# Layer 2 of a four-layer graph network reads its edge products in four transfers a step instead of one

### What does this kernel compute?

```python
def _L2_gnn_ref(h, edge_index, e, w1, b1, w2, b2, wg, bg, wu, bu):
    src, dst = (edge_index[0], edge_index[1])
    msg_in = jnp.concatenate([h[src], h[dst], e], axis=-1)       # 128 + 128 + 64 wide
    messages = jax.nn.silu(msg_in @ w1 + b1) @ w2 + b2
    gates = jax.nn.sigmoid(msg_in @ wg + bg)
    messages = messages * gates
    agg = jax.ops.segment_sum(messages, dst, num_segments=n)
    agg = agg / jnp.maximum(deg, 1.0)[:, None]
    return jax.nn.silu(jnp.concatenate([h, agg], axis=-1) @ wu + bu)
```

### What does the change do?

The read of a quad becomes four transfers of 128 KB, one per item, where one of 512 KB stood. In each of the 128 partitions the 4 KB that lay together in DRAM become four pieces of 1 KB. The first two begin, as before, after `add_done`. The third and the fourth wait for `acc_done` as well: for the accumulation of index 1 (the L1342 right behind L1447 in the step before) and of index 2 (the L1342 right behind L1434 in the step before). L1434 waits until all four have landed.

```diff
@@ load_products, on SyncE
                 def body(q, k, live):
-                    if live(2):
-                        held(sp, ph["add_done"], q - 1)
-                    sp.dma_start(E2[:, k % 2, :, :].rearrange("p j f -> p (j f)"),
-                                 e_pre[bass.ds(q, 1) if not isinstance(q, int) else slice(q, q + 1), :, :, :].rearrange("o p j f -> p (o j f)")).then_inc(e_back[k % 2], 16)
+                    of = e_pre[bass.ds(q, 1) if not isinstance(q, int) else slice(q, q + 1), :, :, :]
+                    for j in range(4):
+                        if live(2) and j == 0:
+                            held(sp, ph["add_done"], q - 1)
+                        if live(5) and j >= 2:
+                            held(sp, ph["acc_done"], 4 * q - 20 + j)
+                        sp.dma_start(E2[:, k % 2, j, :], of[:, :, j, :].rearrange("o p f -> p (o f)")).then_inc(e_back[k % 2], 16)
@@ edges2, on VectorE
                     def with_products(q, k):
-                        dve.wait_ge(e_back[k % 2], landed(16, 2, q, k, 0))
+                        dve.wait_ge(e_back[k % 2], landed(64, 2, q, k, 0))
```

### What did one profiled run look like?

How to read it: one execution, slowest core, us unless ns; L and a number is a source line. 1 busy time by engine, 2 the same in 40 slices (tenths; PEclk the granted TensorE clock), 3 DMA queues, 4 the chain that set the end, 5 groups by cost and what they waited for, 6 DMA issues and landing times. The chain is left out here.

```text
span 5590.1 us, 110632 instructions
## 1 busy us (share of the span) xinstructions
PE 4235.6 (76%) x20886; PEld 3047.0 (55%) x20887; DVE 3457.6 (62%) x10803; ACT 1911.9 (34%) x5490; POOL 3869.2 (69%) x3395
## 2 busy tenths in 40 slices
PE   0178888788888256766666789989989788888888
PEld 0166666566666144544444567777777545555555
DVE  4265565555555253333333678788888768888886
ACT  0122222222222022222222334344344445555554
POOL 2178888888888247777777177777777277777773
PEclk9855555555555577778887899999999889999999
DMA  5755555555555435555555266666666133333332
GB/s 133 225 85 70 71 70 71 70 71 70 70 70 66 103 106 180 177 182 179 178 181 179 89 189 189 189 189 191 190 189 189 59 58 57 57 57 57 57 57 53
DMA packets 801126, 660.16 MB, mean 118 GB/s; under 512 B 441609, under 2 KB 682099, under 8 KB 800506
## 3 DMA queue, kind: packets, MB, share of 16 engines
q0 software_dynamic: 217824, 319.22, 27.4%
q1 hardware_dynamic: 583226, 340.12, 22.1%
HBM read 464.78 MB, written 225.68 MB: 124 GB/s over the span
## 5 line engine op out<-in xcount | busy, mean ns | idle before, releaser
L654 POOL DMA_INDIRECT G<-table,src_it x2496 | 2501.3, 1002 | 903.9 <-issue 753.2
L630 POOL DMA_INDIRECT sums<-work,idx x832 | 1296.4, 1558 | 283.0 <-issue 190.6
L1342 DVE TENSOR_TENSOR big<-bank,big 128x129 f32 (+2 forms) x2496 | 879.5, 352 | 839.7 <-PE bank L750 528.4
L784 PE MATMUL bank<-work 128*128 128x128 f32 x1664 | 626.3, 479 | 209.2 <-DVE work L1389 181.7
L880 PE MATMUL bank<-big,oh 128*128 128x320 f32 x1664 | 592.5, 460 | 113.8 <-DVE big L1342 111.1
L1003 ACT ACTIVATE work<-bank,work 128x128 f32<-128x128 f32 x832 | 305.8, 368 | 1082.7 <-PE bank L776 1082.7
L784 PEld LDWEIGHTS bank<-work 128*128 128x128 f32 x1664 | 410.0, 305 | 399.7 <-DVE work L1389 397.0
L776 PE MATMUL bank<-big,work 128*128 x1664 | 580.0, 451 | 0.0
L750 PE MATMUL bank<-G,oh 128*128 128x129 f32 x1664 | 315.0, 348 | 327.5 <-DMA G<-table,src_it 324.3
L1381 DVE TENSOR_SCALAR work<-G,src_it 128x128 f32<-128x128 int32 x832 | 264.8, 318 | 393.4 <-PE bank L784 389.1
L1329 DVE TENSOR_TENSOR oh<-iota,rel_it 128x512 f32<-128x512 f32 x625 | 426.3, 682 | 90.0 <-issue 88.7
(11 more groups left out here) (228 smaller groups left out, 6725.2 us busy)
## 6 DMA issues: line engine op xcount, KB each, us to landing
e_pre<-work SPq DMA_DIRECT2D x208, 512.0 KB
work<-e_pre SPq DMA_DIRECT2D x208, 512.0 KB
G<-e_src SPq DMA_DIRECT2D x832, 64.0 KB, 3.0
G<-table,src_it POOLq DMA_INDIRECT x2496
work<-e_a SPq DMA_DIRECT2D x832, 32.0 KB
e_a<-in_edge_attr_dram POOLq DMA_DIRECT2D x1, 25000.0 KB, 100.5
sums<-work,idx POOLq DMA_INDIRECT x832, 3.6
work<-e_a SPq DMA_DIRECT2D x832, 4.0 KB
```

Source lines behind the costliest of these rows:

```text
L630: pool.indirect_dma_start(sums[k % COPIES], bass.IndirectOffsetOnAxis(ap=idx[:, k:k + 1], axis=0), z_out[:, k, :], None, compute_op=ALU.ad ...
L654: pool.indirect_dma_start(G[:, k, 0:wid], None, tab, bass.IndirectOffsetOnAxis(ap=src_it[:, n:n + 1], axis=0)).then_inc(quad_in[layer - 1] ...
L784: t.matmul(bank[4 + s % 2][:, 0:P], same[:, s % 4, :], scaled[:, s % 4, :], start=True, stop=True).then_inc(ph["sum_done"], 1)
L1342: v.tensor_tensor(to, ps, to, ALU.add).then_inc(EDGE[layer]["acc_done"], 1)
```

### How long did it take before?

| what | value |
|---|---|
| median of three runs | 5590.71 us (5590.15 to 5590.87) |
| the profiled execution | 5591.76 us, its span 5590.1 us |
| GpSimd busy over the span | 3869.2 us (69%) |
| TensorE busy over the span | 4235.6 us (76%) |
| VectorE busy over the span | 3457.6 us (62%) |
| layer 2, 3300 to 4200 us of the span: mean share of the 16 DMA engines | 0.61, at 189 GB/s |

### What was predicted before the run?

The prediction took the row of gathers on GpSimd to bound layer 2; the change removed nothing from GpSimd, PE or VectorE and the read had slack, so the sum was 0: 5590 us, between 5563 and 5632 us.

### What happened to the run time?

The kernel needs nearly the same time, 0.36% more.

| | before | after |
|---|---|---|
| median of 8 runs of each, side by side | 5590.79 us | 5610.55 us |
| ratio | 1 | 1.0036, 95% interval 1.0025 to 1.0047 |
| profiled execution, its span | 5591.76, 5590.1 us | 5609.19, 5607.6 us |
| GpSimd busy over the span | 3869.2 us | 3887.7 us |
| VectorE busy over the span | 3457.6 us | 3459.5 us |

The page of the changed kernel answers the first line of the earlier trace rows and lists the reads. The columns are those of the page before: busy time and mean of one, then idle time before it; in the last line the size of one transfer.

What follows compares the result with a forecast made beforehand.

Steps and rivals of the forecast that it cites:

- GpSimd waited for nobody: Layer 2, 3300 to 4200 us: gathers on GpSimd run without waiting, 1.385 us each with gaps, 5.54 us for a step's four.
- A sum of 0: Layer 2's read: all four quarters fit in their slack, so the change adds 0 on the path.
- the last quarter: Fourth 128 KB transfer of the read: begins after L1342 at 3607.86, has 4.07 us, estimated to land in 3.2 to 3.9.
- The road to a faster kernel: Layer 2 gathers: if the read's burst stretches them, spreading it takes 0.03 us off each, 25 us, giving 5566 us.
- The road to a slower kernel: Layer 2: fourth quarter takes 4.3 us, its loop with L1434 and L1342 5.75 instead of 5.54; adds 44 us, 5635 us.
- slower by over 0.2%: Outcome class for the whole kernel's time, chance 0.28; within 0.2% had 0.46, faster by over 0.2% had 0.26.

### Why was the prediction wrong?

**The main cause.** The kernel became 19.8 us slower because the read, split into four transfers and in part begun later, now ends while the rows of the fourth and last gather of a quad (the four items of a step) are on their way. Those rows land 1.896 us after the gather's end instead of 1.796. VectorE's addition waits for them. The next quad's third gather does not finish before the addition has ended, nor its fourth before the one-hot comparison that follows the addition on VectorE by a constant 1.59 us. So the 0.10 us goes round every step: 5.541 us became 5.640, and 208 x 0.099 = 20.6 us. That a late read delays the rows is shown by experiment: one unsplit read, merely begun later, raised the landing to 1.942 us and the time by 26.8 us. Which hold closes the loop is read from constant distances in the traces.

**"GpSimd waited for nobody" was the step that failed.** The prediction read the gathers as back-to-back work, since the idle time before each was a constant 0.30 us of "issue". The wait is inside the duration: undisturbed gathers take 0.95 us, the third of a quad took 1.14 us on average and ended 0.82 us after the end of the addition in nearly every step. The fourth took 1.29 us and ended 0.82 us after the one-hot comparison in every step looked at. With half of the addition left out, the third gather fell from 1138 to 947 ns and the kernel ran 82 us faster. The Trainium skill, in "SBUF — State Buffer", section "SBUF: two separate sides", describes VectorE and GpSimd as sharing one port pair under an exclusive lock, taken by a VectorE operation with two SBUF inputs against a GpSimd one that reads SBUF. The trace agrees as far as it goes: the two VectorE operations of this loop with both inputs in SBUF hold gathers, to the constant 0.82 us, and a gather beside the pair that takes one input from PSUM took an undisturbed 0.95 us. That it is this lock which holds them, no run isolates.

**A sum of 0, because the read had slack, was right of the read and wrong of the time.** The prediction gave the last quarter 4.07 us and estimated 3.2 to 3.9 us for its landing; the median was 2.94 us, and in the steps looked at it was never the last to land. What the sum put at nothing on its path was the effect of the read on the landing of the gathered rows. The place for such a term is visible in the trace before: there the read ended 2.6 us before the addition, about when the fourth gather did or sooner. The missing term measured 0.10 us per step.

**The road to a faster kernel did not exist.** The prediction held it possible that the read's burst lengthened the gathers (1080 ns against 963 in the other layers) and that spreading it would shorten them. With the read cut from 512 KB to 4 KB a step, and the traffic from 189 to 95 GB/s, the time stayed within 0.1% and the gathers at 1083 ns. The length over the undisturbed 0.95 us comes from the holds by VectorE.

**The road to a slower kernel was another one.** The prediction's slower case, 44 us, had the last quarter land after all else and form its own loop (its terms 1.23, 0.2 and 4.3 give 5.73 us, not the 5.75 it used, and so 40 us). It gave slower by over 0.2% a chance of 0.28; the time did come out in that class, by a mechanism that it had not named. With one unsplit transfer begun some 1.5 us later the kernel took 5621.96 us against 5595.13, yet the gathered rows still ended 139.5 us of the addition's wait and the read 3.8 us.

**What of the change costs what.** Four transfers begun right behind one another cost 12.8 us in pieces of 1 KB and 12.3 us in pieces of 4 KB, with a read of 4.9 to 5.3 us instead of 3.65. So the number of transfers accounts for most of the cost. A part of the piece size is not excluded, as the 4 KB transfers also had another shape, 32 partitions each. With the two later begins it was 17.2 us in 4 KB pieces and 19.8 us for the change itself, 5 and 7 us more. Each cost has an interval of some 5 us or more to either side, so that part is less certain than the rest. That a late single transfer costs 26.8 us shows that lateness is enough and several transfers are not needed.

**What stays open.** How a read in flight delays the rows of a gather on the same engines was not taken apart. The Trainium skill, in "DMA: Bandwidth & Descriptors", section "Queues, rings and completion order", says that an engine takes packets from its queues in turn; no run here isolates that from other causes. The time of the read's end is not the whole measure either: with the one late transfer the rows took 1.85 us where the read had landed less than 0.9 us after the gather's end, with the four transfers of the change 1.79 us. No run changed the one-hot comparison alone, so how much each of the two holds contributes is not measured.

### What carries over to other kernels?

Where the consumer waits for all pieces anyway, splitting a transfer that already has slack gains nothing by itself and moved its end here from 3.65 to 5.60 us after its begin; ask what else is on the DMA engines at the new end, and whether that is what the slowest loop waits for. A duration that varies for the same instruction can be a hidden wait: list the durations by their place in the step and look for an end on another engine at a constant distance. Keep background transfers away from the time in which the critical one lands. In this kernel that mattered more than their total: halving the traffic gave nothing, and a landing 0.1 us later per step cost 20 us.

### What did the runs show of the hardware?

- An indirect gather begun while a VectorE operation with both inputs in SBUF ran (the addition of 1.23 us, the comparison of 0.68 us) ended 0.82 us after that operation, with a standard deviation of 2 to 3 ns. An undisturbed gather takes 0.95 us in all. The wait is reported as busy time of GpSimd.
- The rows of a quad's fourth 128 KB gather landed 1.80 us after its end with or without 512 KB of reads elsewhere in the step, and 1.96 to 2.18 us after it, by kernel, where a read landed over 1.1 us after the gather's end.
- Four transfers of 128 KB begun 0.5 us apart took 4.87 us (1 KB pieces, 128 partitions each) and 5.26 us (4 KB pieces, 32 partitions each) from the first begin to the last landing, one of 512 KB 3.65 us.
